# Attention stage: own-block term by masked copy on VectorE, an earlier copy of turned probabilities, TensorE's passes as a loop

**Trace summary.** One profiled execution on the slowest core, in us unless ns is written; L12 is line 12 of the kernel. 1 busy time (PEld: TensorE's weight loads), 2 busy tenths in 40 slices (PEclk: granted clock), 3 DMA queues, 4 the chain that ended last, 5 costly groups with the idle time before them and its releaser, 6 DMA issues. The chain is left out here.

```text
span 647.3 us, 22689 instructions
## 1 busy us (share of the span) xinstructions
PE 532.1 (82%) x9068; PEld 359.9 (56%) x9068; DVE 444.7 (69%) x1623; ACT 343.4 (53%) x739; POOL 193.5 (30%) x169
## 2 busy tenths in 40 slices
PE   3516899999999898998999677888969878889695
PEld 2314666666666666676666553545646435456462
DVE  6522666666667565766766458787976888879767
ACT  2422566565666554666656532658742426587323
POOL 4016302233212233211330233105842331058422
PEclk9866999999999999999999979899996998999969
DMA  8984433244443244442340180000000100000001
GB/s 190 273 222 111 114 84 92 78 122 121 111 104 86 67 122 121 111 105 74 86 114 4 35 211 1 1 17 22 4 1 2 32 1 1 17 22 4 3 1 33
DMA packets 40346, 47.17 MB, mean 73 GB/s; under 512 B 7105, under 2 KB 31937, under 8 KB 40257
## 3 DMA queue, kind: packets, MB, share of 16 engines
q1 hardware_dynamic: 40256, 45.85, 27.5%
HBM read 38.63 MB, written 7.21 MB: 71 GB/s over the span
## 5 line engine op out<-in xcount | busy, mean ns | idle before, releaser
L673 PE MATMUL psum<-rel,qd 128*32 128x256 f32 (+9 forms) x2048 | 127.8, 347 | 25.1 <-DMA qs<-q_parts 19.3
L520 POOL TENSOR_TENSOR qd<-qr,cst 128x512 f32<-128x512 f32 (+1 forms) x32 | 76.0, 2375 | 207.1 <-DMA qr<-q_late 159.3
L630 ACT ACTIVATE pt<-psum 128x128 f32<-128x128 f32 (+3 forms) x128 | 55.9, 437 | 94.2 <-PE psum L718 94.2
L718 PE MATMUL psum<-cst,pr 128*128 128x128 f32 x640 | 98.2, 284 | 0.4 <-DVE pt L582 0.4
L576 DVE TENSOR_REDUCE negm<-psum 128x1 f32<-128x32 f32 (+9 forms) x160 | 52.5, 339 | 40.7 <-PE psum L697 31.9
L673 PEld LDWEIGHTS psum<-rel,qd 128*32 128x32 f32 x2048 | 46.4, 110 | 56.4 <-issue 28.1
L718 PEld LDWEIGHTS psum<-cst,pr 128*128 128x128 f32 x640 | 67.7, 140 | 17.5 <-issue 13.3
L582 DVE COPY pt<-psum 128x128 f32<-128x128 f32 (+3 forms) x128 | 62.3, 486 | 20.1 <-PE psum L718 19.2
L686 PE MATMUL psum<-ks,qs 96*32 96x32 bf16 (+15 forms) x1024 | 74.1, 282 | 0.0
L624 ACT ACTIVATE pr<-psum,negm 128x32 f32<-128x32 f32 (+9 forms) x160 | 56.1, 405 | 14.2 <-DVE negm L576 13.4
L1568 PE MATMUL psum<-ex_sb,c_xnT 128*128 128x512 f32 x128 | 60.4, 623 | 2.8 <-DVE res L1112 2.5
(11 more groups left out here) (190 smaller groups left out, 911.8 us busy)
## 6 DMA issues: line engine op xcount, KB each, us to landing
qr<-q_late SPq DMA_DIRECT2D x16, 768.0 KB, 6.9
rel<-in_relx SPq DMA_DIRECT2D x16, 272.0 KB, 6.8
qr<-q_late SPq DMA_DIRECT2D x16, 256.0 KB, 4.2
q_parts<-qpt SPq DMA_DIRECT2D x12, 256.0 KB, 4.6
qs<-q_parts SPq DMA_DIRECT2D x16, 192.0 KB
cum_l<-in_head_sel SPq DMA_DIRECT2D x8, 384.0 KB, 7.1
qs<-q_parts SPq DMA_DIRECT2D x16, 128.0 KB
k_parts<-kpt SPq DMA_DIRECT2D x12, 128.0 KB, 5.0
```

Of the source, the lines that this page charges most:

```text
L520: nc.gpsimd.tensor_tensor(qd[i][:, blocks, :].rearrange("p k (b a) -> p b k a", a=QB), qr[i][:, :, :].rearrange("p b (k a) -> p b k a", a= ...
L630: nc.scalar.activation(pt[t][:, :, r, :], t_bank[m % T_BANKS][:, 0:(t + 1) * P].rearrange("p (j m) -> p j m", m=P), ACT.Copy).then_inc(ev[ ...
L673: last = nc.tensor.matmul(to[row:row + 32, 0:hi - lo], qd[i][:, first // QB, 32 * c:32 * c + 32], rel[i][:, N - first + lo:N - first + hi] ...
L718: last = nc.tensor.transpose(t_bank[m % T_BANKS][:, j * P:(j + 1) * P], pr[n][:, j * P:(j + 1) * P], ident)
```

**Timings so far.**

| what | before |
|---|---|
| median of 3 runs | 650.73 us (648.75 to 652.83) |
| the profiled execution's own time | 649.05 us |
| its span in the trace | 647.3 us |
| TensorE matmul busy, whole span | 532.1 us (82%) |
| VectorE busy | 444.7 us (69%) |
| ScalarE busy | 343.4 us (53%) |
| TensorE in the stretch from 60 to 340 us, in the attention | 261.42 of 280 us, clock at full speed |
| VectorE in the same stretch | 184.62 of 280 us |

**Computes.**

```python
def srel_skew(x):
    b, h, n, _ = x.shape
    v = jnp.pad(x, ((0, 0), (0, 0), (0, 0), (1, 0)))
    return v.reshape(b, h, n + 1, n)[:, :, :n, :]
...
ns = jnp.arange(n) + (MAXLEN - n)
ex = rel_embed[ns].reshape(n, NH, HD).transpose(1, 0, 2)
srel = srel_skew(jnp.einsum('bhnd,hmd->bhnm', qx, ex))
inv_dim = 1.0 / np.sqrt(d / NH)
qk = (jnp.einsum('bhnd,bhmd->bhnm', qx, kx) + srel) * inv_dim
mask = 1000000000.0 * jnp.triu(jnp.ones((n, n), dtype=x.dtype), 1)
atten = jax.nn.softmax(qk - mask, axis=-1)
out = jnp.einsum('bhnm,bhmd->bhnd', atten, vx).transpose(0, 2, 1, 3).reshape(b, n, d)
return out @ Wp.T + bp
```

**Patch.** The constants get two tables of 32 columns: TAIL (the mask value where a key of the own block is later than the row, else 0) and PAST (1 where the key is earlier than the row). GpSimd fills the tail of `rr` with TAIL once, at the start. For each pair of wide steps VectorE copies, with PAST as the predicate, the first 32 columns of the relative ring (the same relative values, by the period of 256) into the tail; the 12 small matmuls of a wide step on TensorE go away. VectorE's copy of the turned probabilities of a head's step 10 is made at step 14, ahead of the pair's maximum, and no longer at step 15 between the pair's two last maxima. TensorE's passes become a loop as on the other engines, with waits whose values are computed from the loop's counter.

```diff
+    own = (r // (P // 2) * QB + r % QB)[:, None]
+    c[:, C_TAIL:C_TAIL + TQ] = np.where(k[None, :] > own, np.float32(NEG), 0)
+    c[:, C_PAST:C_PAST + TQ] = k[None, :] < own
...
-    def steps(engine, step, loop=True):
+    def steps(engine, step):
 
         for m in range(LAG):
             step(0, m)
-        if not loop:
-            for it in range(PASSES - 1):
-                for m in range(LAG, LAG + STEPS):
-                    step(it, m)
-            for m in range(LAG, LAG + STEPS):
-                step(PASSES - 1, m)
-            return
         with engine.Fori(0, PASSES - 1) as it:
             for m in range(LAG, LAG + STEPS):
                 step(it, m)
...
             for r in range(4):
-                nc.gpsimd.memset(rr[:, r, MAXLEN:], 0.0).then_inc(tail_ok, 1)
+                nc.gpsimd.tensor_copy(rr[:, r, MAXLEN:], cst[:, C_TAIL:C_TAIL + TQ]).then_inc(tail_ok, 1)
...
                 nc.vector.memset(gap[:, 0:1], 0.0)
+                ring = slice(m % R_RING, m % R_RING + 2)
+                nc.vector.copy_predicated(rr[:, ring, MAXLEN:], cst[:, C_PAST:C_PAST + TQ].bitcast(mybir.dt.int32).unsqueeze(1).to_broadcast([P, 2, TQ]),
+                                          rr[:, ring, 0:TQ]).then_inc(first_ok, 1)
                 for k in pair:
...
-                dve.wait_ge(first_ok, 2 * wide_pairs(it, m))
+                dve.wait_ge(first_ok, 3 * wide_pairs(it, m))
...
             def step(it, m):
                 early = m % 2 and m % TILES >= WIDE
+                copy_first = m % TILES // 2 == TILES // 2 - 1
+                if m % 2 == 0 and copy_first:
+                    turned_copy(it, m - TURN)
                 if due(it, m) and not early:
                     row_max(it, m)
                 if m % 2:
                     if due(it, m - PV) and ends_head(m - PV):
                         out_copy(it, (m - PV) // TILES)
-                    if due(it, m - TURN - 1):
+                    if due(it, m - TURN - 1) and not copy_first:
                         turned_copy(it, m - TURN - 1)
...
-                        nc.tensor.matmul(s[row:row + 32, 0:w], qs[i][:, c, 2 * first:2 * first + 2 * QB], ks[i][:, c, 0:w],
-                                         start=n >= WIDE, stop=False, skip_group_check=True)
+                        last = nc.tensor.matmul(s[row:row + 32, 0:w], qs[i][:, c, 2 * first:2 * first + 2 * QB], ks[i][:, c, 0:w],
+                                                start=n >= WIDE, stop=n >= WIDE, skip_group_check=True)
                 if n >= WIDE:
-                    for k in range(2):
-                        first = n * TQ + k * QB
-                        for c in range(2):
-                            row = 64 * k + 32 * c
-                            nc.tensor.matmul(s[row:row + 32, w - TQ:w], qd[i][:, first // QB, 32 * c:32 * c + 32],
-                                             rel[i][:, N - first + w - TQ:N - first + w], start=False, stop=False, skip_group_check=True)
-
+                    last.then_inc(s_ok, 1)
+                    return
                 for c in range(4):
                     last = nc.tensor.matmul(s[32 * c:32 * c + 32, w - TQ:w], a.msel[:, 32 * c:32 * c + 32], a.mneg[:, :],
                                             start=False, stop=True, skip_group_check=True)
...
-            steps(pe, step, loop=False)
+            steps(pe, step)
```

More of the change, by code:

```diff
@@ L72 @@
 C_PICK = C_REV + E
-C_W = C_PICK + 2 * CS
+C_TAIL = C_PICK + 2 * CS
+C_PAST = C_TAIL + TQ
+C_W = C_PAST + TQ
 KD = 96
@@ L437, in attend @@
     pv_ok = sem("b_out")
-    tail_ok = sem("b_no_relative_for_own_keys")
-    first_ok, r_ok, rc_ok = sem("b_max_of_first_keys"), sem("b_relative"), sem("b_relative_copied")
+    tail_ok = sem("b_own_keys_masked")
+    first_ok, r_ok, rc_ok = sem("b_own_keys_and_max_of_first_keys"), sem("b_relative"), sem("b_relative_copied")
     ot_ok, ott_ok, rec_ok, o_ok = sem("b_out_copied"), sem("b_out_turned"), sem("b_recip"), sem("b_out_done")
```

**Predicted.** It took TensorE to set the attention's pace, busy 261.42 of 280 us. From 650.7 us it took 8.6 for small matmuls and 9 for the early copy, added 8 for the loop: 641 us, 626 to 669 in 8 of 10 cases.

**Effect.** The kernel now needs 2.6% less time.

The changed kernel took 634.02 us (median; 632.27 to 634.86), the kernel before 649.74 us beside it. The ratio is 0.9738, with a 95% interval of 0.9693 to 0.9783: 2.6% faster by that ratio; the two medians lie 15.7 us apart. The profiled execution took 634.05 us, its span is 632.3 us. Ratios leave out executions over 1.5% slower than the fastest of their kernel, medians count them.

What follows compares the result with a forecast made beforehand.

Steps and rivals of the forecast that it cites:

- the three terms of its sum: Attention on TensorE: 8.6 us saved by small matmuls, 9 us by the early copy, 8 us added by the loop.
- The loop: TensorE's passes in the attention: computing waits and jumping back cost 7 to 10 us, entered in the sum as 8.
- about 1 us a jump: TensorE's loop over the attention passes: a guessed 1 us for each of 7 jumps back.
- the computed waits: TensorE's loop: about 8 to 10 waits a pair with values to compute, guessed at a few hundredths of a us a pair.
- The small matmuls: TensorE in the attention: dropping 12 small matmuls saves 0.09 us in each of 96 wide steps, 8.6 us.
- hide the masked copy: VectorE in the attention: 48 masked copies of 0.23 us, 11 us, counted as hidden in 37.6 us of idling.
- The early copy: TensorE's 0.8 us wait a head for VectorE's step 10 copy, 12.7 us over 16 heads, mostly goes; 9 us counted.
- The way to be slower: TensorE's loop: waiting and jumps add 44 us on top of 17.6 us saved, giving 677 us; slower by over 1%: 0.33.
- unhidden waits in each pair: TensorE's loop in the slower case: 0.3 us of unhidden waiting in each of 112 looped pairs, besides 1.5 us a jump.

**Why the predicted time held while its terms did not.**

The prediction was 641 us (626 to 669), faster with a chance of 0.50; 634.02 us were measured. Its range held the time, but the three terms of its sum were all mis-sized, one with the wrong sign, and the errors partly cancelled. That the sum came within 7 us is in part luck.

**The main cause.** The gain lies in the attention, where TensorE sets the pace, and has two parts of like size. Heads without a stall, counted from one head's turning out to the next (clean heads from here on), became shorter, from 18.60 to 18.06 us (0.54 us by 16 heads, 8.6 us). And TensorE's program stopped stalling on its own code: five heads of the unrolled kernel before took 19.7 to 20.5 us, with standstills such as 1.57 us between two matmuls of one line, and these went away with the loop. That these stalls are waits for code is seen in the packets of the queue that brings in instructions: each of the seven issue stalls of the kernel before between 60 and 345 us ended 1.3 to 1.7 us after the end of such a packet, and the changed kernel has neither a packet between 97 and 316 us, while its loop goes round, nor a stall. What the loop is worth was measured by undoing it: the changed kernel with TensorE's passes unrolled again took 1.6% more (ratio to the kernel before 0.9896 in place of 0.9738), and its attention was 12.6 us longer.

**The loop: priced at 8 us of cost, it gained 8 to 13 us, and only because the body became shorter.** This step failed in sign: 8 us is what the stalls of the kernel before added to its heads, 13 us what came back with the unrolling. The prediction guessed about 1 us a jump, for 7 jumps where six are taken, and a few hundredths of a microsecond a pair for the computed waits. In the changed kernel the heads with a jump take 18.05 to 18.08 us like the others, and clean heads take 18.05 to 18.06 us unrolled too, so neither shows. The loop saves the loading of code: the code queue moved 72 packets before, 63 in the changed kernel unrolled, and 29 in the changed kernel.
The same loop around the kernel before, with the 12 small matmuls of a wide step kept, took 704.46 us, 8.4% more than unrolled. A pass holds 856 matmuls and as many weight loads there, 6.7 packets. This body was loaded anew in each of its turns (85 packets in all, 9 in the turn behind a jump), and the heads with one of the six jumps were 10.4 us longer: issue waits of 3.5, 1.2 and 1.8 us, and a granted clock of 0.88 over such a head, where its neighbours have 1.00. With the changed kernel's own instructions and a body of two passes it was alike: 69 packets and 668.11 us. With the changed kernel's loop and only the early copy taken back it was 29 packets and 638.87 us. So the removal of the small matmuls is worth more than TensorE's time for them: it brings the body down to a size that stays loaded.

How long a looped body is can be estimated from the packets, as the records leave out the instructions that compute the waits: the loop around the kernel before loaded seven bodies and 13 packets more than the unrolled program, 6.7 + 13 / 7 = 8.5 packets a body. The kernel with two passes in the body loaded five looped passes and one unlooped one more than the changed kernel, (40 - 5.6) / 5 = 6.9 packets a pass. By these two estimates the limit lies between 6.9 and 8.5 packets; no body of a size between them was run.

The Trainium skill (Runtime: NRT & Kernel Launch, section Instruction fetch mechanics) states that TensorE's instruction memory holds 128 KiB, filled in blocks of 16 KiB or 256 instructions; that is 8 blocks, and the traces agree, with an estimated 6.9 that stay and 8.5 that don't. The same section of the Trainium skill states that a taken branch "whose target isn't in the current 2-page window" forces a fetch before execution can go on. The 3.54 us behind a jump of the long body agree with that. The jump of the short body does not: it goes back over an estimated 6.9 packets, more than two, and brought neither a code packet nor a wait, and the measurement decides. The reading in that section of the Trainium skill that kernels therefore prefer full unrolling did not hold here either: unrolled, the changed kernel is 1.6% slower.

**The small matmuls: priced at 8.6 us, or 0.54 us a head, they gave 0.21 us a head by themselves.** The price came from the first of a head's three wide pairs. In the changed kernel the products of the first and of the third pair do take 0.16 us less (0.43 in place of 0.59 us, 0.54 in place of 0.70 us), but those of the second only 0.06 us, 0.49 in place of 0.55 us: 0.38 us a head and not 0.54 us. The second pair, TensorE in order of time, in the kernel before and in the changed kernel, and there the weight loads of the values behind it:

```profile
201.11 0.36 PE L686 MATMUL psum<-ks,qs 96*32 96x416 bf16 x4
...
201.66 0.62 PE L732 MATMUL psum<-pt,vh 128*32 128x128 f32 x16
```

```profile
210.98 0.55 PE L690 MATMUL psum<-ks,qs 96*32 96x416 bf16 x8
211.47 0.65 PE L731 MATMUL psum<-pt,vh 128*32 128x128 f32 x16
```

```profile
211.46 0.38 PEld L731 LDWEIGHTS psum<-pt,vh 128*32 128x32 f32 x16 [0.36 <-DVE pt L583]
```

So the saved time met VectorE, which the prediction called idle enough to hide the masked copy: these loads now wait for VectorE's copy of turned probabilities. With the masked copy alone, TensorE's wait at the end of a head for VectorE's copy of step 10 grew as well, from 0.80 to 0.96 us, and a clean head took 18.39 us: 3.4 us over 16 heads, not 8.6. The unrolled program also stalled longer on code in that run, 13 us in place of about 8 (why is not shown), and the kernel ended at 651.63 us, no gain at all.

**The early copy: priced at 9 us, it gave 5.3 us.** TensorE waited 0.80 us once a head, ahead of the values, and the prediction put this down to VectorE's copy alone, with the later maximum as the price of moving it. Behind VectorE's copy stood another: ScalarE's copy of step 11, without which the values can't start either. With the copy moved alone the wait went from 0.80 to 0.46 us and was ended by ScalarE; a clean head took 18.27 us. Taken back from the changed kernel, it cost the same 0.33 us a head.

**The way to be slower** was named rightly as the loop, with 44 us of cost on top of what the other terms save; around the kernel before it cost 55 us. Its mechanism was not the one named (unhidden waits in each pair), as clean heads kept their length. Whether it came true was decided by the body's size, which no row priced and the prediction didn't ask about.

**What was given back.** The stage behind the attention started 17.9 us earlier and had 15.6 us of that left after its first projections. These ran at a lower granted clock: in the kernel before the stretch from 373 to 376 us, in the changed kernel that from 355 to 358 us (length, busy us of PE, PEld, DVE, ACT and POOL, granted clock, DMA):

```profile
373.00:376.00 3.00, 3.00 (x27) 2.86 (x26) 2.19 (x13) 0.96 (x3) 1.55 (x2) 1.00 0.83 212
```

```profile
355.00:358.00 3.00, 3.00 (x16) 3.00 (x16) 1.10 (x2) 0.60 (x1) 1.63 (x2) 0.52 0.99 251
```

So TensorE's clock is at 2.4 GHz there in the kernel before, and almost all the time at 1.2 GHz in the changed kernel. Both kernels come there out of the same pauses of 0.4 to 1.1 us at the end of the last head; in the kernel before the clock fell later, at 380 us, where little hung on it. Why it fell sooner was not tested, and one profile of each kernel can't say whether it does so in every execution.

**What to carry to other kernels.**

A loop around an engine's passes can gain or lose by the loading of code alone: compare the code queue's packets with the instructions of the body, see in which stretches these packets come, and look for issue waits inside a line and behind the jump. When work leaves the engine that sets the pace, ask who it will wait for next, and price the move by that wait's second-latest releaser and not by the wait. Terms of a change that were priced one by one can hang on each other; here the loop lost 8.4% without the smaller body and gained 1.6% with it.

**What the runs showed of the hardware that was not expected.**

Code can come late behind data. In the kernel before, the 1.57 us stall ended at 214.38 us. The code queue had one packet from 211.7 to 213 us:

```profile
q8 instruction: 1, 0.02, 5.9%
```

In the 3 us ahead of it the DMA engines were full with the next head's data (length, busy us of PE, PEld, DVE, ACT and POOL, granted clock, DMA):

```profile
208.70:211.70 3.00, 3.00 (x96) 2.66 (x92) 2.09 (x6) 1.97 (x6) 1.28 (x1) 1.00 1.07 255
```

The code packets on which the seven stalls of this kernel ended came 8.0 to 9.5 us after the packet before them, most others in the attention 4 to 7 us. No run moved these data transfers, so that they delay the code is likely and not shown.

A jump back on TensorE cost nothing that shows when the body stayed loaded (heads of 18.05 and 18.08 us in turn), and 10.4 us when it did not, part of it by the clock that fell behind the standstill.

VectorE's masked copy was held up once in each kernel that has it, beside an addition on GpSimd. In the changed kernel, in order of time:

```profile
61.02 4.56 POOL L533 TENSOR_TENSOR x_all<-x_all,bp_sb 128x2048 f32<-128x2048 f32 x1
```

```profile
63.73 1.93 DVE L553 COPY_PREDICATED rr<-cst,rr 128x64 f32<-128x64 int32 x1 [1.46 <-PE psum L690]
```

```profile
66.93 0.64 PE L731 MATMUL psum<-pt,vh 128*32 128x128 f32 x16 [1.64 <-DVE pt L583]
```

The copy that else takes 0.23 us took 1.93 us and ended 0.1 us after GpSimd's addition (61.02 + 4.56 = 65.58 us), and TensorE waited 1.64 us for what came behind it. The Trainium skill (SBUF — State Buffer, section SBUF: two separate sides) states that a VectorE instruction with two SBUF inputs and a GpSimd instruction that reads SBUF lock each other out of a shared pair of ports for a whole instruction; this row agrees. It is the only one of the 48 masked copies that met such an addition. In the four other kernels with masked copies it is again one of 48, it takes 0.80 to 1.63 us, and it ends 0.1 us after the addition. No run took the addition away.
